# Attention over edges: a pair's gathers wait for the first gather of the preceding pair

### Which function is being tuned?

```python
Q = (h @ Wq).reshape(n, H, HD)          # 8 heads of 32
K = (h @ Wk).reshape(n, H, HD)
V = (h @ Wv).reshape(n, H, HD)
score = jnp.einsum('ehd,ehd->eh', K[src], Q[dst]) / np.sqrt(HD) + edge_bias
m = jax.ops.segment_max(score, dst, num_segments=n)
ex = jnp.exp(score - m[dst])
denom = jax.ops.segment_sum(ex, dst, num_segments=n)
attn = ex / denom[dst]
out = jax.ops.segment_sum(attn[:, :, None] * V[src], dst, num_segments=n)
```

### Which lines change?

Each gather gets a semaphore of its own (one per buffer and tile of the pair) in place of one per buffer. Ahead of a pair's two gathers GpSimd now also waits until the first gather of the preceding pair has signalled its end. VectorE waits for the two semaphores of its pair, one after the other.

```diff
-SOFTWARE = (["amax_kv_in"] + [f"kv_in{r}" for r in range(GTURN)] +
+SOFTWARE = (["amax_kv_in"] + [f"kv_in{r}_{j}" for r in range(GTURN) for j in range(GT)] +
...
-        kv_in, idx_ready = [k[f"kv_in{r}"] for r in range(RING)], sem("idx_ready")
+        kv_in = [[k[f"kv_in{r}_{j}"] for j in range(GT)] for r in range(RING)]
+        idx_ready = sem("idx_ready")
...
             def step(u, r, i, first):
                 pool.wait_ge(idx_ready, u + 1)
+                if r > 0:
+                    pool.wait_ge(kv_in[r - 1][0], 16 * (i + 1))
+                elif not first:
+                    pool.wait_ge(kv_in[RING - 1][0], 16 * i)
                 pool.sem_inc(tally, 1)
                 for j in range(GT):
                     pool.indirect_dma_start(kv[r][:, j, :], None, a["kv"], bass.IndirectOffsetOnAxis(
-                        ap=idx[r][:, j:j + 1], axis=0)).then_inc(kv_in[r], 16)
+                        ap=idx[r][:, j:j + 1], axis=0)).then_inc(kv_in[r][j], 16)
...
-                dve.wait_ge(kv_in[r], 16 * GT * (i + 1))
+                for j in range(GT):
+                    dve.wait_ge(kv_in[r][j], 16 * (i + 1))
```

### What does the profiler show before the change?

One profiled execution on the slowest core, in us unless ns is written; L12 is line 12 of the kernel. 1 busy time (PEld: TensorE's weight loads), 2 busy tenths in 40 slices (PEclk: granted clock), 3 DMA queues, 4 the chain that ended last, 5 costly groups with the idle time before them and its releaser, 6 DMA issues. The chain is left out here.

```text
span 2738.0 us, 43867 instructions
## 1 busy us (share of the span) xinstructions
PE 2138.0 (78%) x10923; PEld 1701.1 (62%) x10924; DVE 1437.3 (52%) x3463; ACT 1207.1 (44%) x2528; POOL 863.9 (32%) x864
## 2 busy tenths in 40 slices
PE   8688884766677766776998428839999978899996
PEld 4344443555555555554886426629999967788885
DVE  8589994666666766778444622235642535311111
ACT  3389993555455554552232203315455533222221
POOL 4200004555555555550200163625113030303223
PEclk9899997888898888999999559859999989999998
DMA  4722224555555555551000235533443353555654
GB/s 155 296 91 75 76 77 124 147 149 144 144 148 146 154 144 147 159 145 42 5 0 0 79 111 160 154 95 101 117 115 101 107 177 122 198 192 212 212 188 165
DMA packets 152022, 354.10 MB, mean 129 GB/s; under 512 B 23299, under 2 KB 106696, under 8 KB 147208
## 3 DMA queue, kind: packets, MB, share of 16 engines
q1 hardware_dynamic: 95896, 197.14, 21.6%
q0 software_dynamic: 45520, 145.80, 19.1%
q10 hardware_dynamic: 10528, 10.23, 1.1%
HBM read 275.08 MB, written 78.00 MB: 129 GB/s over the span
## 5 line engine op out<-in xcount | busy, mean ns | idle before, releaser
L952 POOL DMA_INDIRECT kv_pair<-kv,gather_idx x448 | 433.4, 967 | 373.3 <-DVE gather_idx L970 239.2
L1058 PE MATMUL p_edge_q<-QX_kept,onehot_turned 128*128 x904 | 301.0, 463 | 234.1 <-ACT onehot_turned L1020 149.1
L1058 PEld LDWEIGHTS p_edge_q<-QX_kept,onehot_turned 128*128 128x128 f32 x904 | 188.2, 223 | 326.9 <-issue 294.4
L3267 PE MATMUL ge_p<-ge_y_high,ge_counts_wide 128*128 128x256 f32 (+1 forms) x1250 | 325.7, 298 | 12.3 <-ACT ge_counts_wide L2562 7.7
L3267 PE MATMUL ge_p<-ge_y_low,ge_counts_wide 128*128 128x256 f32 (+1 forms) x1250 | 310.7, 286 | 4.4 <-issue 4.3
L1066 PE MATMUL p_sums<-R_kept 128*128 128x265 f32 x896 | 268.8, 427 | 0.0
L3267 PEld LDWEIGHTS ge_p<-ge_y_high,ge_counts_wide 128*128 128x128 f32 x1250 | 242.9, 194 | 15.8 <-ACT ge_counts_wide L2562 8.1
L3267 PEld LDWEIGHTS ge_p<-ge_y_low,ge_counts_wide 128*128 128x128 f32 x1250 | 243.7, 195 | 8.7 <-issue 7.4
L829 PE MATMUL adj_p<-adj_onehot_src,adj_onehot_key 128*128 128x416 f16 x1200 | 234.5, 346 | 7.2 <-ACT adj_onehot_src L852 2.9
L3388 PE MATMUL ge_p<-ge_y,ge_pack 128*128 128x256 f32 x928 | 217.8, 393 | 18.8 <-ACT ge_column_sums L2660 7.9
L977 DVE TENSOR_TENSOR ACC_kept<-ACC_kept,p_sums 128x265 f32 x224 | 95.7, 427 | 257.0 <-remote 167.2
(11 more groups left out here) (576 smaller groups left out, 3903.8 us busy)
## 6 DMA issues: line engine op xcount, KB each, us to landing
ge_pack<-experts SPq DMA_DIRECT2D x29, 2052.0 KB
ge_counts<-adj SPq DMA_DIRECT2D x400, 104.0 KB, 2.3
adj<-adj_counts SPq DMA_DIRECT2D x100, 208.0 KB, 1.9
experts_rows<-slots_in SPq DMA_DIRECT2D x30, 256.0 KB
ge_column_sums<-slots_in SPq DMA_DIRECT2D x30, 256.0 KB
slots_out<-experts_y ACTq DMA_DIRECT2D x29, 256.0 KB
kv_pair<-kv,gather_idx POOLq DMA_INDIRECT x448
slots_in<-R_kept SPq DMA_DIRECT2D x2, 3328.0 KB
```

Of the source, the lines that this page charges most:

```text
L952: pool.indirect_dma_start(kv[r][:, j, :], None, a["kv"], bass.IndirectOffsetOnAxis(ap=idx[r][:, j:j + 1], axis=0)).then_inc(kv_in[r], 16)
L1058: mm = pe.matmul(pQ[q][:, j, 0:QW], oht[v][:, j, :], QX[:, at(w), :].squeeze(1), start=True, stop=True)
L3267: mm = pe.matmul(bank[:, off:off + D], wide[parity][:, j * P:(j + 1) * P], part[:, at(m), :].squeeze(1), start=opening and off == 0 and pa ...
```

### How fast was the old version?

| | us |
|---|---|
| time, median of 3 runs | 2754.62 (2747.29 to 2764.02) |
| profiled execution, its own time | 2739.78 |
| profiled execution, span | 2738.0 |
| GpSimd, the 448 gathers of the changed line: busy | 433.4 |
| GpSimd, idle ahead of them | 373.3 |
| share of DMA engines, from 440 to 1235 us | 0.52 to 0.56 |

### What was predicted before the run?

The prediction took a chain of landing and waking on GpSimd to pace the pairs: 3.95 us against 3.56 us, 87 us more over 223 pairs, forecast 2842 us, range 2745 to 2890.

### Did it help?

Run time went up by 3.9%.

The changed kernel takes 2869.62 us (median; lowest 2859.77, highest 2872.89) against 2760.02 us for the kernel before in the same comparison: ratio 1.0394, with a 95% interval of 1.0373 to 1.0415, slower by 109.6 us. The profiled spans are 2862.6 and 2738.0 us, 124.6 us apart (the profiled execution of the kernel before, 2739.78 us, was quicker than its median), and the stage of the gathers accounts for all of that: from the first gather's start to the last one's it now lasts 921.8 us and lasted 794.2 us.

The account below looks back on a forecast made before the run.

Parts of the forecast that it names:

- a pair can't start before the landing, and that no lookahead hides this: GpSimd's gathers: each pair waits for the preceding pair's first gather; landing and waking make 4.04 us a pair.
- Landing taken as 3.25 us from a lone gather: GpSimd's gathers: a lone gather took 3.6 us from issue to landing, 0.35 us of it for its longer instruction.
- shaded to 3.95 us: Pair time on GpSimd: lowered from 4.04 us, since some of the lone gather's time may be that of a first use.
- the 87 us forecast: Gather stage: 3.95 us a pair against 3.56 us, 0.39 us more on each of 223 pairs.
- letting fewer gathers be under way may remove the common stops: VectorE and ScalarE: some 50 joint stops, 3.8 us on average, 191.9 us without a named release, may go.
- the removal doesn't come off the sum: Gather stage: remaining stops are covered by seven pairs of lookahead, so removing them takes nothing off the 87 us.
- a backlog of gathers may well cause the stops: VectorE and ScalarE: a stop ends shortly after the last of a row of back-to-back gathers has been issued.
- The way to a faster kernel: Gathers land in 2.5 us, a pair takes 3.3 us, about 2697 us in all; faster by over 0.5%: chance 0.2.

### Why the forecast came true, and where its size was off

The main cause of the measured outcome is the new wait of GpSimd on the first gather of the preceding pair. It joins the pairs into one chain, each link of which is a gather's landing (3.36 us after its start, the median of the changed kernel) and the time until GpSimd starts the next one (0.77 us): 4.13 us a pair where it was 3.56. Over 223 pairs that is 127 us, against 124.6 us between the profiled spans and 109.6 us between the medians. Taking the wait out alone, with the new semaphores and VectorE's second wait kept, gave 2730.86 us against 2734.4 for the kernel before, ratio 1.000 (0.9972 to 1.0029). Moving it to the second gather, whose landing comes later, gave 3263.07 us; halving the bytes of each gather under the wait took 0.56 us off a pair.

- *That a pair can't start before the landing, and that no lookahead hides this* was right. VectorE waited for gathers 219 times in the changed kernel, though its indices lie seven pairs ahead.
- *Landing taken as 3.25 us from a lone gather, waking as 0.79 us, and the sum of 4.04 us then shaded to 3.95 us because a first use may be slow*: here the size was off. The landing in the steady chain is 3.36 us, no shorter than that of the lone gather with its longer instruction taken off, so the shading had nothing to stand on; waking, at 0.77 us, was right. The shading is worth 20 us over 223 pairs and the 0.09 us a pair by which 4.13 exceeds the unshaded sum another 20 us; together with the 87 us forecast they make the 127 us of the traces. That the forecast lies closer to the 109.6 us between the medians is owed in part to a kernel before that ran slower there (2760.02 us) than in its profiled execution (2739.78).
- *That letting fewer gathers be under way may remove the common stops of VectorE and ScalarE*, in which both stand still until a release that the profile can't name, came out right, but not for the reason given. The 191.9 us that ScalarE waited without a named release are gone. Yet with half the bytes and no wait as few gathers were under way as in the changed kernel (at most one other at 438 of 448 starts, against 442), and the stops stayed: 176.9 us on ScalarE, 2731.58 us in all. That the removal doesn't come off the sum was right too, since the chain is longer than the old pair with its stops in it.
- *That a backlog of gathers may well cause the stops* did not stand. In the kernel before, gathers landed at most 4.0 us after their start, and at most three others were under way, in 447 of 448 cases at most two; a wait on the pair two before was almost never unfulfilled (1.5 us in all). What the two engines waited for in a stop were increments of TensorE's semaphores, which came 4.2 us late on average where they were over 1 us late, and never more than 0.02 us late in the changed kernel. Why they come late is open. They came on time wherever each pair had to wait for a landing, and were less late (2.0 us) where the wait stood between the two gathers of a pair. This points to gathers issued one behind the other without a pause, but no run isolated that.
- *The way to a faster kernel, landings of 2.5 us once the backlog is gone*, failed on the same point: there was no backlog, no row stood behind the 2.5 us, and the landing was 3.36 us.

The Trainium skill's page "DMA: Bandwidth & Descriptors", section "Anatomy of one DMA — SWDGE (gpsimd) path", gives a fixed part of about 2.0 us and a part that grows with the bytes at 436 GB/s. By that an estimate for 266 KB is 2.6 us, and for half of it 0.3 us less. No run here took the fixed part by itself; the measured landing of 3.4 us from the start and the 0.56 us that half the bytes saved are both more, and the measurement decides.

### What carries over to other kernels?

A wait that an engine makes on the end of its own transfer turns a pipeline into a chain: price one turn of it as landing plus waking plus what is issued in between, and divide by the pairs that the turn covers. That is the least a pair can take, not what it will take: where the turn covered two pairs, something else set the pace. Here the same kind of wait cost 3.9% with the chain over one pair, gained 2.6% where it stood between the two gathers (3.22 us a pair, where the chain alone made 2.7), and did next to nothing two pairs back (0.3% slower). A landing time is to be read from the transfer's own row, not from the busy time of the instruction that issues it, and a measured price is not shaded without a row that says so.

### What did the runs show of the hardware?

- GpSimd starts a gather about 0.8 us after the event that releases it: 0.77 us after a landing in the changed kernel, 0.76 us with the wait on the second gather, 0.79 us after an index copy in the kernel before.
- In the stage of the gathers, increments of TensorE's semaphores can come several us after the end shown for the matmul (52 of 168 recorded for one semaphore in the kernel before, by 4.2 us on average), and VectorE and ScalarE stop until then; no recorded increment by these two engines came over 0.04 us late. The stops don't depend on the bytes: without a wait on a landing, at a DMA share of 0.28 and at 0.55, they cost ScalarE 177 and 183 us.
- A gather's instruction took 0.95 us in the median of every kernel, but about 1.44 us for 140 of the 224 first gathers where the wait was on the second gather of the preceding pair; what makes it longer there stays open.
- The granted clock differed at nearly the same pace of the pairs. Between 660 and 880 us it was 0.86 in the kernel without the wait at half the bytes (3.53 us a pair on average, with stops) and 1.00, the level of 2.4 GHz, with the wait at half the bytes (3.57 us a pair, without stops); with the wait on the second gather (5.95 us a pair) it was 0.69. The rows of the last two, with the columns of busy time and count of PE, PEld, DVE, ACT and POOL, granted clock, DMA share and GB/s:

```profile
660.00:880.00 220.00, 140.29 (x620) 99.92 (x620) 148.35 (x371) 113.39 (x371) 125.50 (x124) 1.00 0.28 75
```

```profile
660.00:880.00 220.00, 133.88 (x371) 90.66 (x372) 89.67 (x227) 68.17 (x222) 81.76 (x75) 0.69 0.33 90
```
